# Attention values as half-row matmuls on two banks at once, with the feed-forward matmuls gathered in one gap

### Which function is being tuned?

```python
# x: (2, 8192, 1024) float32, 16 heads of 64
def attn(x):                                   # x is layer-normed
    xh = x.reshape(B, T, 16, 64)
    xc = xh - mean(xh, axis=1)
    corr = softmax(einsum('bthd,bThd->bhtT', xc, xc), -1)
    return einsum('bhtT,bThd->bthd', corr, xh).reshape(B, T, D)

def ffn(x, w1, b1, w2, b2):                    # 1024 -> 4096 -> 1024
    h = relu(q11(q4(x) @ q4(w1).T + q4(b1)))   # q4, q11: rounding to few mantissa bits
    y = q11(q4(h) @ q4(w2).T + q4(b2))
    return where(keep, y / 0.8, 0)             # keep: fixed random mask

x = x + attn(layernorm(x))
x = x + ffn(layernorm(x), w1, b1, w2, b2)
```

### Which lines change?

Each value matmul is split into two row halves. In one gap, rows 0 to 63 of the exponentials are multiplied for one head and rows 64 to 127 for the other head, for both key tiles of the phase; in the next gap the heads change places. Each half matmul has its own weight load, so 16 loads and 16 matmuls stand in a gap where 8 and 8 stood. The values come two phases after their scores, with 8 exponential buffers instead of 4. The feed-forward matmuls of a phase all follow the second half. In phase 2 of a pair both halves of the first two tiles come together, and the transposes at a pair's end move from phase 2 to phase 3.

```diff
-NE = 4
+NE = 8
-ATT_PH = 2
+ATT_PH = 3
...
-                if n and i == 1:
+                if n and i == 2:
                     evacuate(n - 1)
-                if n and i == ATT_PH + 1:
+                if n and i == ATT_PH:
                     residual(n - 1)
...
-    def values(n, i, which=(0, 1)):
+    def values(n, i, second):
         vb = t["vres"][n] if n < 7 else t["vb"][(n + 1) % 2]
-        te.wait_ge(S["exp"], n * NKT + 2 * i + which[-1] + 1)
...
+        swap = second ^ i % 2
+        if second:
+            te.wait_ge(S["swap"], n * NPH + i + 1)
+        else:
+            te.wait_ge(S["exp"], n * NKT + 2 * i + 2)
...
+                if n:
+                    te.wait_ge(S["ev_nv"], 2 * n)
+        for kt in (2 * i, 2 * i + 1):
             e = t["e"][(n * NKT + kt) % NE]
-            for h in range(2):
-                if kt == 0 and n:
-                    te.wait_ge(S["ev_nv"], 2 * (n - 1) + h + 1)
-                for q in range(4):
-                    ins = te.matmul(t["nv"][h][:, q, :], e[:, h * SW + q * 128:h * SW + (q + 1) * 128],
-                                    vb[:, 1 + kt * VC + h * HD:1 + kt * VC + (h + 1) * HD],
-                                    start=(kt == 0 and q == 0), stop=(kt == NKT - 1 and q == 3))
-        if which[-1]:
-            ins.then_inc(S["av"], 1)
+            for q in range(4):
+                for r in range(2):
+                    h = r ^ swap
+                    rows = slice(r * 64, (r + 1) * 64)
+                    ins = te.matmul(t["nv"][h][:, q, :], e[rows, h * SW + q * 128:h * SW + (q + 1) * 128],
+                                    vb[rows, 1 + kt * VC + h * HD:1 + kt * VC + (h + 1) * HD],
+                                    start=(kt == 0 and q == 0 and not second),
+                                    stop=(kt == NKT - 1 and q == 3 and bool(second)), tile_position=(r * 64, 0))
+        ins.then_inc(S["av" if second else "swap"], 1)
...
-            work = FFN_AT[n * NPH + i]
-            for fs, u, k in work[:1]:
+            if i > 2:
+                values(n, i - 2, 0)
+            elif n and i < 2:
+                values(n - 1, NPH - 2 + i, 0)
+            scores(n, 2 * i + 1)
+            if i == 2:
+                for fs, u, k in FFN_AT[n * NPH + i]:
+                    ffn(fs, u, k)
+                values(n, 0, 0)
+                values(n, 0, 1)
+                continue
+            if i > 2:
+                values(n, i - 2, 1)
+            elif n:
+                values(n - 1, NPH - 2 + i, 1)
+            for fs, u, k in FFN_AT[n * NPH + i]:
                 ffn(fs, u, k)
...
-    nc = bass.Bass("TRN2", target_bir_lowering=False)
+    nc = bass.Bass("TRN2", target_bir_lowering=False, dynamic_dma_scratch_size=4096)
```

More of the change, by code:

```diff
@@ L774, in transposes @@
             ins.then_inc(S["ktp"], 1)
-    def values(n, i, which=(0, 1)):
+    def values(n, i, second):
         vb = t["vres"][n] if n < 7 else t["vb"][(n + 1) % 2]
-        te.wait_ge(S["exp"], n * NKT + 2 * i + which[-1] + 1)
[L781 to L784, removed]
-            e = t["e"][(n * NKT + kt) % NE]
-            for h in range(2):
-                if kt == 0 and n:
-                    te.wait_ge(S["ev_nv"], 2 * (n - 1) + h + 1)
-                for q in range(4):
-                    ins = te.matmul(t["nv"][h][:, q, :], e[:, h * SW + q * 128:h * SW + (q + 1) * 128],
-                                    vb[:, 1 + kt * VC + h * HD:1 + kt * VC + (h + 1) * HD],
-                                    start=(kt == 0 and q == 0), stop=(kt == NKT - 1 and q == 3))
-        if which[-1]:
-            ins.then_inc(S["av"], 1)
+        swap = second ^ i % 2
[3 more added lines that the diff above has]
+            te.wait_ge(S["exp"], n * NKT + 2 * i + 2)
+            if i == 0:
+                if n >= 7:
+                    te.wait_ge(S[f"l_v{(n + 1) % 2}"], 16 * ((n - 7) // 2 + 1))
+                if n:
+                    te.wait_ge(S["ev_nv"], 2 * n)
+        for kt in (2 * i, 2 * i + 1):
+            e = t["e"][(n * NKT + kt) % NE]
+            for q in range(4):
[7 more added lines that the diff above has]
+        ins.then_inc(S["av" if second else "swap"], 1)
     def aux_free(x):
@@ L873, in tensor_program @@
                 ln2_sums(s - 1)
-            work = FFN_AT[n * NPH + i]
-            for fs, u, k in work[:1]:
-                ffn(fs, u, k)
[L877 to L890, removed]
+            if i > 2:
[14 more added lines that the diff above has]
+            for fs, u, k in FFN_AT[n * NPH + i]:
+                ffn(fs, u, k)
+    for i in (NPH - 2, NPH - 1):
+        for second in range(2):
+            values(NPAIR - 1, i, second)
     sums, squares = t["aux"][BANK["sum", NS - 1, 0]], t["aux"][BANK["sum", NS - 1, 1]]
@@ L1034, in build_program @@
         names = ["init", "l_c", "dve", "act", "stat", "rstd", "norm_a", "norm_p", "nmr", "tp", "kt_ev", "ktp", "kev", "s_v7",
-                 "kcent", "qk", "exp", "av", "ev_nv", "attT", "identf", "resid", "acc", "psq", "lnsum", "auxev", "rstd2", "xq", "hq", "ffn",
+                 "kcent", "qk", "exp", "av", "swap", "ev_nv", "attT", "identf", "resid", "acc", "psq", "lnsum", "auxev", "rstd2", "xq", "hq", "ffn",
                  "wq", "masked", "yout",
```

### What did one profiled run look like?

How to read it: one execution, slowest core, us unless ns; L and a number is a source line. 1 busy time by engine, 2 the same in 40 slices (tenths; PEclk the granted TensorE clock), 3 DMA queues, 4 the chain that set the end, 5 groups by cost and what they waited for, 6 DMA issues and landing times.

```text
span 2259.9 us, 63800 instructions; the slowest of 8 cores (2250.7 to 2259.9 us)
## 1 busy us (share of the span) xinstructions
PE 1992.3 (88%) x23700; PEld 1079.4 (48%) x23700; DVE 1169.9 (52%) x1665; ACT 2022.1 (89%) x2253; POOL 215.9 (10%) x257
## 2 busy tenths in 40 slices
PE   1258888888889999999999999999999899999776
PEld 1235455555445555555555555555554455555333
DVE  5756777777655655111376653111654453113872
ACT  3479899999999999999999999999998899997641
POOL 3410111111100000000000000000000000000000
PEclk9999999999999999999999999999999999999888
DMA  8957555655533333233433332333333322412333
GB/s 269 319 174 225 184 180 185 178 180 183 192 122 119 119 119 109 102 133 133 146 115 104 106 114 91 133 124 108 131 126 109 112 99 102 132 58 67 112 126 112
DMA packets 62166, 313.54 MB, mean 139 GB/s; under 512 B 8112, under 2 KB 12208, under 8 KB 47536
## 3 DMA queue, kind: packets, MB, share of 16 engines
q1 hardware_dynamic: 53424, 282.16, 38.6%
q0 software_dynamic: 8448, 27.30, 3.0%
HBM read 250.45 MB, written 58.99 MB: 137 GB/s over the span
## 4 chain that ended last, share of the span: by engine, by line
ACT 42%; PE 33%; DVE 9%; issue 8%; DMA 6%; ACTq 1%; DVEq 0%; SPq 0%; POOL 0%; POOLq 0%
ACT e L683 40%; PE aux L855 11%; PE sc L754 11%; PE nv L790 10%; DMA xb<-x_tok 3%; DMA wl<-w_piece 2%; DVE st L410 1%; ACTq L682 1%; DVE tc L397 1%; ACT vall L663 1%; DVE tz L583 1%; PE aux L819 1%; DMA w1t<-w1q 1%; DVE tb L396 0%; DMA b2q<-b2f 0%
## 5 line engine op out<-in xcount | busy, mean ns | idle before, releaser
L683 ACT ACTIVATE e<-sc 128x1024 bf16<-128x1024 f32 x2048 | 1891.0, 1107 | 50.4 <-PE sc L754 44.4
L754 PE MATMUL sc<-kb 64*128 64x512 bf16 x4096 | 807.9, 383 | 88.8 <-ACT e L683 72.7
L790 PEld LDWEIGHTS nv<-vb,e 128*128 128x128 bf16 x12800 | 538.0, 98 | 285.9 <-issue 202.8
L790 PE MATMUL nv<-vb,e 128*128 128x65 bf16 x12800 | 661.4, 195 | 3.8 <-DVE att L453 2.2
L754 PEld LDWEIGHTS sc<-kb 64*128 64x128 bf16 x4096 | 245.7, 93 | 364.5 <-issue 324.4
L855 PE MATMUL aux<-xq,w1t 128*128 128x512 bf16 x1024 | 356.6, 389 | 29.8 <-DVE resid L466 13.4
L855 PE MATMUL aux<-hq,w2t 128*128 128x512 bf16 x960 | 327.3, 386 | 11.1 <-DMA w2t<-w2q 9.6
L790 PE MATMUL nv<-vall,e 128*128 128x65 bf16 x3584 | 186.4, 195 | 0.3 <-DVE att L453 0.3
L508 DVE TENSOR_SCALAR ta<-aux,b1q 128x512 f32<-128x512 f32 x96 | 71.9, 749 | 218.5 <-PE aux L855 218.5
L527 DVE TENSOR_SCALAR ta<-aux,b2q 128x512 f32<-128x512 f32 x22 | 16.5, 751 | 314.6 <-PE aux L855 314.3
L855 PEld LDWEIGHTS aux<-xq,w1t 128*128 128x128 bf16 x1024 | 98.2, 97 | 151.7 <-issue 127.5
(11 more groups left out here) (98 smaller groups left out, 1198.8 us busy)
## 6 DMA issues: line engine op xcount, KB each, us to landing
vb<-Vd SPq DMA_DIRECT2D x25, 2080.5 KB, 10.4
kb<-Kd SPq DMA_DIRECT2D x24, 2048.0 KB, 9.4
xb<-x_tok SPq DMA_DIRECT2D x16, 2048.0 KB, 11.3
wl<-w_piece SPq DMA_DIRECT2D x64, 512.0 KB, 4.2
w1t<-w1q SPq DMA_DIRECT2D x128, 256.0 KB, 3.1
w2t<-w2q SPq DMA_DIRECT2D x32, 1024.0 KB, 5.4
Kd<-kb SPq DMA_DIRECT2D x8, 2048.0 KB, 10.6
Vd<-vall SPq DMA_DIRECT2D x7, 2080.5 KB, 16.7
```

Source lines behind the costliest of these rows:

```text
L683: a.activation(t["e"][k % NE], t["sc"][k % 2], AF.Exp, bias=t["shift"], scale=1.0).then_inc(S["exp"], 1)
L754: ins = te.matmul(t["sc"][k % 2][:, h * SW:(h + 1) * SW], kb[rows, kt * 128:(kt + 1) * 128], kb[rows, s * SW:(s + 1) * SW], start=True, st ...
L790: ins = te.matmul(t["nv"][h][:, q, :], e[:, h * SW + q * 128:h * SW + (q + 1) * 128], vb[:, 1 + kt * VC + h * HD:1 + kt * VC + (h + 1) * H ...
```

### How fast was the old version?

| what | us |
|---|---|
| median of 3 runs | 2258.22 (2258.13 to 2259.19) |
| the profiled execution | 2261.43 |
| its span on the slowest core | 2259.9 |
| busy: TensorE matmuls | 1992.3 (88%) |
| busy: TensorE weight loads | 1079.4 (48%) |
| busy: ScalarE | 2022.1 (89%) |
| busy: VectorE | 1169.9 (52%) |
| exponentials, 2048 | 1891.0 |
| score matmuls, 4096 | 807.9 |
| value matmuls, 16384 | 847.8 (661.4 + 186.4) |

### What was predicted before the run?

TensorE was taken to bound feed-forward phases: 1.83 - 0.20 + 0.36 = 1.99 us, above ScalarE's 1.83. About 730 phases x 0.16 = 117 us, less 5 us for pair-boundary stalls, gave 2370 us, range 2230 to 2450.

### Did it help?

The edit cost 6.2% of the run time.

The changed kernel took 2399.15 us (median of 4 runs, 2394.69 to 2434.86) against 2258.7 us (4 runs, 2258.13 to 2259.58) for the kernel before, run on the same chip: a ratio of 1.0615, 95% interval 1.0594 to 1.0636. It is slower by about 140 us. The 2434.86 us is a run in which the cores of one die had a lower granted clock (0.88 to 0.89 against 0.96 to 0.97 on the other); medians in this text count such runs, ratios leave them out.

What follows compares the result with a forecast made beforehand.

Steps and rivals of the forecast that it cites:

- half loads 27 ns apart: Value matmuls in feed-forward phases: sixteen loads need 0.43 us per gap, adding 0.36 us per phase; 117 us net in all.
- The step on changes of shape: TensorE's feed-forward phases: each array-shape change shows as about 0.10 us; four become two, about 0.20 us less per phase.
- the first stage has room and hardly moves: First stage: scores wait for ScalarE there, so added TensorE work hardly changes its time.
- pair ends only shift waits by fractions of a microsecond: Pair boundaries: later values and eight exponential buffers only shift waits by fractions of a microsecond.
- the 5 us that the forecast took off for pair ends: Pair boundaries: 5 us subtracted from the sum for stalls that a longer phase hides.
- The other side named: Feed-forward phases: parallel half loads leave TensorE 1.63 us, ScalarE sets pace; 26 us less, 2232 us; chance of faster 0.28.

### Why the prediction had the size right and the reason wrong

**The outcome.** The forecast was 2370 us, slower, in a range of 2230 to 2450; the time was 2399 us. The direction and most of the size came out, but by another mechanism than the one that the sum was built on. Its only large term, 117 us for half loads that TensorE takes in one after the other, did not occur; what cost the time was not in the sum. That the number lay near was luck.

**The main cause.** Splitting the value matmuls doubles their instructions, and TensorE's instructions then arrive late when bulk transfers run beside them. With full-row matmuls put back and nothing else changed, the kernel took 2308.8 us instead of 2399.2, and the stops inside runs of value matmuls went from 69.9 us to 1.6 us. The instruction queue moved 3.34 MB with full rows and 5.44 MB with halves: 2.10 MB for 32,768 more loads and matmuls is 64 bytes each, in 128 more packets. Each of the 52 stops ended 1.28 to 1.59 us after a packet of the instruction queue had landed; a moment taken at random lies 1.20 to 1.65 us after a landing in 7% of the cases. With halves kept and the 2 MB reloads of keys and values cut to 512 columns, the stops of the last three stages fell from 25.0 to 1.3 us and those of the first stage stayed (40.0 against 44.9 us). This ties them to bulk transfers, the only thing that was taken away there. Why the packets come late beside bulk transfers (a place in a queue, or slower memory) no run here separates. One stop: TensorE stood still for 5.87 us in the middle of sixteen matmuls, with the DMA share at 1.00 or more; one packet of the instruction queue moved in it, and TensorE worked again 1.54 us after its landing. The page "Advanced Engine Details and Errata" of the Trainium skill, section "ISA Cache", says that the instruction cache works in lines of 16 KB, 256 instructions; the trace agrees with the size: each of the queue's 332 packets has 16,384 bytes, which is 256 times the 64 bytes.

**Each stop costs more than its length.** After the one of 5.87 us the granted clock was 0.50, the 1.2 GHz level, until 5 us after TensorE worked again; scores then took 0.61 to 0.64 us instead of 0.39. After a wait of 4.42 us for the value banks the clock was 0.50 as well, and ScalarE stopped twice more, 1.00 and 0.91 us.

**The budget.** Adding the pieces one by one to the old schedule, medians: later values, eight buffers and later transposes, with full rows, 2257.0 us (0.36% below the kernel before beside it); the feed-forward in one gap, +24 (2280.9); half rows, +85 (2366.3); VectorE's reading of the banks behind its feed-forward work, +33 (2399.2). The three pieces are 142 us, the whole loss. Each is good to some 3 us, since the kernel before itself took 2258.7, 2260.8 and 2263.7 us beside the three groups of runs. The two prices in the middle depend on the order in which they are added: with half rows, spreading the feed-forward again won nothing (2364.5 against 2366.3 us). Taken in that order, half rows cost 107 us (2257.0 to 2364.5) and the gathered feed-forward 2. The price of reading the banks late is 28 us with full rows (2308.8 against 2280.9) and 33 with halves.

**The step that failed: half loads 27 ns apart.** From the two half loads of a scores pair, which together last 0.12 us where one lasts 93 ns, the forecast took 27 ns per load, 0.43 us for sixteen, so 1.99 us for TensorE's phase and 117 us in all. Measured: sixteen half loads and matmuls take 0.25 us, as eight full ones did. Loads for different halves of the array do run beside each other. The page "TensorEngine Tiling (Array Packing)" of the Trainium skill, section "Key Properties", says that different tiles can load weights and multiply in parallel, and the trace agrees with this 0.25 us. The spacing within one pair was read as a rate; two items show a start offset, not a rate. So TensorE's work in a phase did not rise to 1.99 us. It took 1.89 us at normal pace, and not for lack of array time, since one of the two scores in it waits for ScalarE: without that wait the short gap would be 0.47 us (0.22 and 0.25) beside the long one's 1.10, 1.57 us in all.

**The step on changes of shape was right.** A change between half-array and whole-array matmuls was priced at 0.10 us and two of four were to go: scores to values now takes 0.21 to 0.22 us instead of 0.33. The Trainium skill, "TensorEngine Tiling (Array Packing)", section "Key Properties", says that a change of tiling mode drains the engine; the 0.10 us are what it costs here. But the saving does not reach the end, because it lands in the gap that then waits for ScalarE.

**The step "the first stage has room and hardly moves" was wrong.** ScalarE's layer-norm statistics of the first stage's rows came at 640.9 us before and at 692.0 us after, on the slowest core of each; over the eight cores the mean went from 637 to 676 us. So 39 to 51 us of the loss arose up to there, where the large transfers of keys, values and weights run and 44.9 of the 69.9 us of instruction stops lie. It is all due to the half rows: with full rows put back alone the statistics came at 639.9 us.

**The step "pair ends only shift waits by fractions of a microsecond" was wrong,** and so were the 5 us that the forecast took off for pair ends. The change moved the reading of the value banks from phase 1 to phase 2, and there VectorE's program takes up the feed-forward units put off from the phases before first. Where one had ended, that is over 4 us of work ahead of the banks; TensorE waited up to 4.6 us for them. It could be read from the code: before, the banks were read in phase 1, ahead of all of it. With the reading put first again the kernel took 2366.3 us instead of 2399.2.

**The other side named.** "If the half loads run at once, ScalarE alone sets the pace and the time is 2232 us": its condition came true and its time did not. Even a free array does not help while instructions stop, the gaps are 0.79 and 1.10 us, and the banks are read late.

### What carries over to other kernels?

Price a split matmul by its instructions as well as by the array: look at the bytes of the instruction queue, and at how full the DMA engines are beside it. When a step of one engine's program moves by a phase, read what stands before it there in every case, not only on average. With two score buffers, spread the other work so that each gap stays below the time of one exponential; the sum over both gaps is not enough.

### What did the runs show of the hardware that was not expected?

- Sixteen 64-row loads and matmuls (65 columns each) on alternating halves of the array and two banks take 0.25 us, the time of eight 128-row ones: one half matmul with its load every 16 ns on average.
- TensorE stood still for up to 5.9 us between two matmuls of one run, with no semaphore wait, at 40,084 matmuls and as many loads; at 23,700 the value matmuls lost 1.6 us to this in all (full rows, same schedule). The stops ended 1.28 to 1.59 us after a 16,384-byte packet of the instruction queue had landed, in 52 of 52 cases.
- A stop of 5.87 us brought the granted clock to 0.50 for 8 us and more, so a 6 us stop was followed by some 5 us of matmuls at half speed.
